# A decoder layer on eight cores: x loaded with the constants, attention scales spread, shuffled or repeated, the recurrence by tile, experts on centred x3

## The chip, the cores and the metric

One Trainium2 chip; all 8 cores run the same program, each on one of the 8 sequences of the batch. The time is the device time of the slowest core in microseconds (us). The engines of a core are PE (TensorE), ACT (ScalarE), DVE (VectorE), POOL (GpSimd) and SP (SyncE, which issues the loads here).

## The reference

One sequence is 128 rows of 256. Three parts stand in a row, each behind a layernorm and added to x:

```python
q, k, v = (xn @ (codes * repeat(scales, 32)) + b for each of q, k, v)      # 256 -> 16 heads of 128
attn = softmax(q k^T / sqrt(128)) v                                        # per head
x2 = x + attn @ (wo_codes * repeat(wo_scales, 32)) + bo
# recurrence over the 128 steps, per channel, with keys = layernorm(x2) and values = ctx
y_t = (sum of past e^k v decayed + e^(u+k_t) v_t) / (the same without v)
x3 = x2 + y
# experts on layernorm(x3): a shared one and 7 routed ones, top 3 by a softmax gate
out = x3 + sum_e weight_e * (silu(xn3 @ W1_e) * (xn3 @ Wg_e)) @ W2_e
```

The quantised attention weights come as codes and as scales, one scale for 32 rows. Everything is float32.

## The kernel before

The program is one list of instructions for each engine, ordered by hand, with semaphores between them. Attention goes through four groups of four heads (`GH`), 512 columns each. Weights are loaded as chunks of 128 x 1024 floats (512 KB): Q, K, V codes of a group are one chunk each, its output codes another. `LOADS` is the order of the attention chunks, 24 of them, then come 12 chunks of experts. SP issues all loads into 14 buffers (`w_st`) and waits for a buffer's last reader before it reuses it.

A chunk of codes is multiplied by its scales in one of two ways. For the eight chunks in `SPREADS`, TensorE spreads the few scale rows over the partitions with a 0/1 matrix (`spread_scales`, `spread`) into PSUM, and VectorE multiplies (`scale`, L518). The other chunks come with a second chunk of repeated scales (KS, VS, OS): VectorE (L522) or GpSimd (`scale`, L308) multiplies the two in SBUF.

TensorE has two forms of product. In the plain one (`project_T`, L750, and L805) both operands are float32 and each product is issued as two matmuls. In the split one (`split_mm`, L717) an operand is cut into a high and a low part in float32r, and three of the four combinations are added up. ScalarE makes the high part of a chunk by a cast (`high_part`, L378), GpSimd or VectorE the low part by a subtraction (`low_part`, L298 and L529). `PARTS` are the attention chunks that are split (V of all groups, outputs of groups 0 and 1); all expert chunks are split too. `LOW_POOL` and `LOW_VECTOR` say who takes which low part: 14 go to GpSimd, 5 (one of them a half) to VectorE.

A group runs as follows: Q and K projections, bias on VectorE (`biased`), scores (L768), row maximum (L540) and its scaled negative (L543), exponentials on ScalarE (L388), normalisation of the probabilities in SBUF (L551), transposes, attention (L784), output projection into one PSUM bank (`w_ps`). The work of group g-1 is woven into that of group g.

Layernorm is VectorE's statistics, GpSimd's power -1/2 (`rstd_of`, L292) and a product on VectorE (L496). The recurrence is two scans over both 128-channel tiles at once (L619, L624), sums and reciprocals on VectorE, then x3 = x2 + y on TensorE. x3 is normalised, transposed, split, and used by the gate and the experts. `keep_warm` (L813) issues 9, 18 and 9 matmuls whose result nobody reads, in three places of this stretch. The gate (`gate`, L655 to L675) is a chain of tiny VectorE instructions; `gated` makes the hidden tile of an expert (L683, L685), and up 0's hidden tile stands in VectorE's list between the second and the third part of the gate. The order of experts' steps is written out by hand:

```python
EXPERTS_TENSOR = "U0 U1 U2 T0 U3 D0 T1 U4 T2 D1 T3 D2 U5 T4 U6 U7 D3 T5 D4 T6 T7 D5 D6 D7".split()
EXPERTS_SCALAR = "t0 t1 t2 H0 t3 H1 t4 H2 H3 t5 H4 t6 t7 H5 H6 H7".split()
EXPERTS_VECTOR = "h1 L0 h2 h3 L1 L2 h4 L3 W4 h5 L4 h6 h7 L5 L6 L7".split()
```

U is an up projection (both halves of 256 columns), t its tanh, h the hidden tile, T its transposes, H and L their high and low parts, D the down projection, W a low part of a chunk.

## Time and profile before

| | |
|---|---|
| runs | 106.08, 108.68, 108.97 us; median 108.68 |
| profiled execution | 107.18 us, its span 104.9 us on core 3 |
| spans of the cores | 101.2 to 104.9 us |
| read from HBM, per core | 19.57 MB |
| busy share (page, core 6) | PE 81%, PEld 71%, DVE 79%, ACT 39%, POOL 50% |

The span goes from the first to the last instruction of a core; the time has the launch around it as well. PE is TensorE's matmuls, PEld its weight loads, which run beside them. A busy share is a mean over stages with different limits, so the stages are read one by one.

### The profile page before, as it was taken

The page shows a single profiled execution, that of the slowest core. Times are in us where ns is not written, and L with a number is a line of the kernel's source. Part 1 is how long each engine was busy: PE and PEld are TensorE (multiplying, and loading weights), DVE is VectorE, ACT ScalarE, POOL GpSimd, SP SyncE. Part 2 cuts the span into 40 slices and gives each one's busy share as a digit, 9 for nine tenths or more (in the row PEclk, how much of TensorE's full clock was granted, in tenths as well). Part 3 has the DMA queues.
Part 4 walks back from the last instruction along what each step waited for, and adds up shares of the span by engine and source line. Part 5 has one row for each costly group of instructions (what it writes and reads, how often), then busy time and mean ns, then how long its engine had stood idle before and what let it go on. Part 6 is the DMA issues. An engine that isn't in the chain of part 4 may idle for free.

```text
span 104.5 us, 1399 instructions; the slowest of 8 cores (101.2 to 104.9 us)
## 1 busy us (share of the span) xinstructions
PE 85.1 (81%) x470; PEld 73.9 (71%) x470; DVE 82.3 (79%) x122; ACT 40.3 (39%) x96; POOL 52.3 (50%) x41
## 2 busy tenths in 40 slices
PE   3932999999999599767999899992792099999990
PEld 3912799899999499657888588860580078988980
DVE  3079935997999999999878759599799999477531
ACT  5200440075097107740789089830451022322320
POOL 4048127208906993879217259299999960000000
PEclk9997559999999999999988888888568856888888
DMA  1779999999999999999899998000000000000001
GB/s 43 167 244 313 333 332 342 345 328 347 323 351 311 347 305 327 333 347 246 242 329 307 298 358 276 27 0 0 0 0 0 0 0 0 0 0 0 0 0 50
DMA packets 6053, 19.77 MB, mean 189 GB/s; under 512 B 800, under 2 KB 1312, under 8 KB 6048
## 3 DMA queue, kind: packets, MB, share of 16 engines
q1 hardware_dynamic: 6048, 19.70, 58.9%
q8 instruction: 3, 0.05, 0.2%
q14 instruction: 2, 0.02, 0.0%
HBM read 19.57 MB, written 0.13 MB: 189 GB/s over the span
## 4 chain that ended last, share of the span: by engine, by line
DVE 34%; PE 31%; DMA 15%; SPq 8%; issue 6%; ACT 3%; POOL 1%; DVEq 0%
DMA w_st<-weights 15%; PE w_ps L717 8%; PE bc_ps L717 5%; SPq L275 5%; PE bc_ps L813 5%; DVE oSl L564 3%; DVE w_s9l L529 2%; DVE w_s7l L529 2%; DVE x3Tl L642 2%; DVE r L665 2%; DVE w_st L522 2%; DVE front L667 2%; DVE front L666 2%; PE s_ps L768 2%; DVE w_st L518 2%
## 5 line engine op out<-in xcount | busy, mean ns | idle before, releaser
L388 ACT ACTIVATE probs<-s_ps,nmx 128x128 f32<-128x128 f32 x16 | 5.7, 366 | 19.1 <-DVE nmx L543 19.1
L308 POOL TENSOR_TENSOR w_st<-w_st 128x1024 f32<-128x1024 f32 (+1 forms) x5 | 11.1, 2220 | 1.8 <-DMA w_st<-weights 1.8
L813 PE MATMUL bc_ps<-sc,spread 128*128 128x512 f32 x36 | 10.5, 448 | 0.0
L750 PEld LDWEIGHTS q_ps<-xnf,w_st 128*128 128x128 f32 x64 | 9.5, 227 | 0.4
L750 PE MATMUL q_ps<-xnf,w_st 128*128 128x128 f32 x64 | 9.5, 311 | 0.0
L813 PEld LDWEIGHTS bc_ps<-sc,spread 128*128 128x128 f32 x36 | 7.8, 219 | 1.5
L750 PE MATMUL k_ps<-xnf,w_st 128*128 128x128 f32 x64 | 8.1, 280 | 0.0
L750 PEld LDWEIGHTS k_ps<-xnf,w_st 128*128 128x128 f32 x64 | 7.7, 197 | 0.1
L298 POOL TENSOR_TENSOR w_s2l<-w_st,w_s2h 128x1024 fp32r<-128x1024 f32 x2 | 5.7, 2866 | 3.6 <-ACT w_s2h L378 3.6
L298 POOL TENSOR_TENSOR w_s1l<-w_st,w_s1h 128x1024 fp32r<-128x1024 f32 x2 | 4.9, 2462 | 5.1 <-ACT w_s1h L378 5.1
L518 DVE TENSOR_TENSOR w_st<-w_st,bc_ps 128x512 f32<-128x512 f32 x10 | 6.4, 676 | 0.3 <-DMA w_st<-weights 0.3
L298 POOL TENSOR_TENSOR w_s0l<-w_st,w_s0h 128x1024 fp32r<-128x1024 f32 x2 | 4.7, 2360 | 2.9 <-ACT w_s0h L378 2.9
L292 POOL TENSOR_TENSOR rstd<-veps,mhalf 128x1 f32<-128x1 f32 x3 | 1.7, 557 | 8.9 <-DVE veps L492 8.9
L724 PE MATMUL t_ps<-ident,h 128*128 128x128 f32 x6 | 1.5, 331 | 4.8 <-DVE h L685 4.8
L469 ACT ACTIVATE th<-bc_ps 128x256 f32<-128x256 f32 x4 | 1.5, 385 | 9.6 <-DVE h L685 5.0
L298 POOL TENSOR_TENSOR w_s3l<-w_st,w_s3h 128x1024 fp32r<-128x1024 f32 x2 | 5.2, 2601 | 0.0
L817 PE MATMUL bc_ps<-ident 128*128 128x128 f32 x16 | 3.8, 431 | 1.7 <-POOL ident L314 1.7
L551 DVE TENSOR_TENSOR probs<-probs,rinv 128x512 f32<-128x512 f32 (+1 forms) x5 | 5.0, 1003 | 0.2
L522 DVE TENSOR_TENSOR w_st<-w_st 128x1024 f32<-128x1024 f32 x4 | 4.9, 1215 | 0.0
L805 PE MATMUL w_ps<-w_st,oT 128*128 128x256 f32 x16 | 4.7, 425 | 0.0
L817 PEld LDWEIGHTS bc_ps<-ident 128*128 128x128 f32 x16 | 3.5, 330 | 1.7 <-POOL ident L314 1.7
L298 POOL TENSOR_TENSOR w_s6l<-w_st,w_s6h 128x1024 fp32r<-128x1024 f32 x1 | 2.4, 2366 | 4.2 <-ACT w_s6h L378 4.2
(277 smaller groups left out, 245.6 us busy)
## 6 DMA issues: line engine op xcount, KB each, us to landing
w_st<-weights SPq DMA_DIRECT2D x36, 512.0 KB, 13.2
sc_raw<-scales SPq DMA_DIRECT2D x1, 256.0 KB, 3.1
row<-rows SPq DMA_DIRECT2D x1, 135.0 KB, 12.6
x<-x_in SPq DMA_DIRECT2D x1, 128.0 KB, 3.8
ctxT<-ctx_in SPq DMA_DIRECT2D x1, 128.0 KB, 15.2
out<-x SPq DMA_DIRECT2D x1, 128.0 KB, 1.8
cst<-consts SPq DMA_DIRECT2D x1, 33.0 KB, 6.6
```

The costliest lines, as they stand in the source:

```text
L275: sp.dma_start(stage(i)[:], weights[i]).then_inc(w_ld[i % STAGE], 16)
L298: pool.tensor_tensor(lo[:, at], whole(i)[:, at], hi[:, at].bitcast(F32), ALU.subtract).then_inc(w_lo_pool, 1)
L308: pool.tensor_tensor(w, w, stage(sc_)[:, at], ALU.mult).then_inc(done, 1)
L388: a = act.activation(probs[:, i, :], s_ps[:, i * S:(i + 1) * S], ACT.Exp, bias=nmx[:, i:i + 1], scale=SCALE, accum_out=rsum[:, i:i + 1])
L518: dve.tensor_tensor(half, half, spread_banks(c)[k][:], mult).then_inc(row_mul, 1)
L522: dve.tensor_tensor(stage(codes)[:], stage(codes)[:], stage(sc_)[:], mult).then_inc({K: k_mul, V: v_mul, O: o_mul}[m], 1)
L551: dve.tensor_tensor(probs[:, some], probs[:, some], each, mult).then_inc(p_norm, 1)
L717: mm = pe.matmul(out_, l[a], r[b], start=start and n == i == 0, stop=stop and n == len(passes) - 1 and i == len(pairs) - 1)
L750: mm = pe.matmul(ps[:, i * S:(i + 1) * S], w[:, at:at + DH], xnf[:, kt], start=kt == 0, stop=kt == KT - 1)
L805: mm = pe.matmul(w_ps[:, 0:D], oT[g % 2][:, i], w[:, at[i]:at[i] + D], start=False, stop=g == NG - 1 and i == GH - 1)
L813: pe.matmul(bc_ps[1][:], lhs, sc[:], start=True, stop=True)
L817: pe.matmul(bc_ps[1][:, 0:P], ident[:], ident[:], start=True, stop=True)
```

## The change

- Loads. x and the constants are one transfer, the first; the scales to be spread are 64 rows, loaded once, not twice. The bias and gate rows come repeated for all partitions. 14 scale rows per block of 32 partitions come in four small transfers (`shuf_rows`). There are 31 chunks, not 36, and 18 buffers.
- Scales. Six chunks are spread and multiplied by VectorE as before. Seven are shuffled: VectorE copies one row of each 32-partition block to the block's 32 partitions (`stream_shuffle`), half a chunk at a time, and GpSimd multiplies (V of group 3: into PSUM, and VectorE multiplies). Three keep a chunk of repeated scales, multiplied by GpSimd. `POOLED` is GpSimd's order.
- Products. Only V of group 2, all ups and the last four downs are split; all else is plain. GpSimd takes all 11 low parts, VectorE none.
- Attention. ScalarE adds the bias of Q for three groups and applies 1/sqrt(128); exponentials stay in PSUM, and the normalisation reads them there. x with its bias is added at the end of attention.
- Recurrence. Layernorm's scaling is the diagonal matrix with which TensorE transposes the centred x2. Scans, exponentials and products go tile by tile; TensorE adds the sums. TensorE also accumulates the transposed, centred x3 (`centre`), and the experts work on that: the missing factor rstd comes in later, in the tanh's scale (`half_r`), the gate's logits and the experts' weights (`half_r2`).
- Gate. Its intermediate tiles lie in PSUM (`gp`, `gb_ps`, `top`, `r2`), and up 0's hidden tile is made ahead of its second part.
- Warming matmuls: 8, 1 and 2, not 9, 18 and 9.

The diff, cut; declarations, buffers and the host's layout of arrays are left out:

```diff
+OVER = 4
+LOADS = [(0, Q), (0, K), (0, V), (1, Q), (1, K), (1, V), (2, Q), (2, K), (2, OVER + K), (2, V), (0, O),
+         (3, Q), (3, OVER + Q), (3, K), (1, O), (3, V), (2, O), (3, O), (3, OVER + O)]
 FFN = len(LOADS)
+SPREADS = [(0, Q), (0, K), (0, V), (1, Q), (1, K), (0, O)]
+SHUFFLES = [(1, V), (2, Q), (2, V), (3, K), (1, O), (2, O), (3, V)]
+SHUFS = 3
+POOLED = [(1, V), (2, Q), (2, K), (2, V), (3, Q), (3, K), (1, O), (2, O), (3, O)]
 NFFN = 3 * EXP // 2
-SPREADS = [(g, m) for g, m in LOADS if (m in (Q, K) and (g, KS) not in LOADS) or (g, m) in ((0, V), (NG - 1, Q))]
...
-EXPERTS_SCALAR = "t0 t1 t2 H0 t3 H1 t4 H2 H3 t5 H4 t6 t7 H5 H6 H7".split()
-EXPERTS_VECTOR = "h1 L0 h2 h3 L1 L2 h4 L3 W4 h5 L4 h6 h7 L5 L6 L7".split()
-WARM_START, WARM_X2, WARM_KEYS, WARM_Y = 8, 9, 18, 9
+EXPERTS_SCALAR = "P7 t1 P8 t2 H0 P9 t3 H1 t4 H2 H3 t5 H4 t6 t7 H5 H6 H7".split()
+EXPERTS_VECTOR = "h1 h2 h3 h4 h5 L4 h6 h7 L5 L6 L7".split()
+WARM_START, WARM_X2, WARM_OWN, WARM_REC = 7, 8, 1, 2
...
                 sp.dma_start(stage(i)[:], weights[i]).then_inc(w_ld[i % STAGE], 16)
-                if i == 0:
-                    sp.dma_start(cst[:], consts).then_inc(cst_ld, 16)
-                elif i == 4:
-                    sp.dma_start(row[:], rows.broadcast_to([P, R_ALL])).then_inc(row_ld, 16)
-                elif i == load_of(NG - 1, VS):
+                if i == load_of(1, K):
+                    sp.wait_ge(rows_clear, 1)
+                    for b in range(P // BLK):
+                        sp.dma_start(shuf_rows[b * BLK:b * BLK + 2 * len(SHUFFLES)], shuf_in[b]).then_inc(shuf_ld, 16)
+                elif i == load_of(1, O):
+                    sp.dma_start(row[:], rows).then_inc(row_ld, 16)
+                elif i == FFN - 1:
...
+            def multiply_shuffled(g, m):
+                c, n = load_of(g, m), SHUFFLES.index((g, m))
+                loaded(pool, c)
+                for k in range(2):
+                    pool.wait_ge(shuffled, 2 * n + k + 1)
+                    half, by = (t[:, k * HALF:(k + 1) * HALF] for t in (stage(c), shuf[n % SHUFS]))
+                    p = pool.tensor_tensor(half, half, by, ALU.mult)
+                p.then_inc(pool_mul, 1)
...
-            pool.tensor_tensor(spread[:, SPREAD_0:], spread_over(ident[:, SPREAD_0:P // 2], BLK),
-                               spread_over(ident[:, P // 2 + SPREAD_0:], BLK), ALU.add).then_inc(spread_rest, 1)
+            pool.wait_ge(ln_x, 1)
+            pool.tensor_tensor(spread[:, SPREAD_0:SPREAD_1], spread_over(ident[:, SPREAD_0:SPREAD_1], BLK),
+                               spread_over(ident[:, P // 2 + SPREAD_0:P // 2 + SPREAD_1], BLK),
...
+            multiply_shuffled(1, V)
+            multiply_shuffled(2, Q)
+            multiply(2, K)
+            multiply_shuffled(2, V)
+            multiply(3, Q)
+            low_part(0)
+            multiply_shuffled(3, K)
+            multiply_shuffled(1, O)
+            multiply_shuffled(2, O)
+            multiply(3, O)
+            low_parts(0, LOW_X2)
             rstd_of(1)
             pool.wait_ge(ctx_ld, 16)
-            pool.wait_ge(past_s, 1)
-            pool.tensor_tensor(seg(past_ev), seg(past_e), ctxT[:], ALU.mult).then_inc(past_v, 1)
-            pool.wait_ge(own_s, 1)
-            pool.tensor_tensor(own_ev[:], own_e[:], ctxT[:], ALU.mult).then_inc(own_v, 1)
+            for ct in range(KT):
...
+                pool.wait_ge(own_s, ct + 1)
+                pool.tensor_tensor(own_ev[:, ct], own_e[:, ct], ctxT[:, ct], ALU.mult).then_inc(own_v, 1)
             low_parts(LOW_X2, LOW_Y)
             rstd_of(2)
-            low_parts(LOW_Y, len(LOW_POOL))
+            low_parts(LOW_Y, EXP + DOWNS)
...
+            def shuffle(g, m, k):
+                n = SHUFFLES.index((g, m))
+                if n < SHUFS:
+                    dve.wait_ge(shuf_ld, 16 * (P // BLK))
+                else:
+                    dve.wait_ge(pool_mul, POOLED.index(SHUFFLES[n - SHUFS]) + 1)
+                dve.stream_shuffle(shuf[n % SHUFS][:, k * HALF:(k + 1) * HALF], shuf_rows[:],
+                                   [2 * n + k] * BLK).then_inc(shuffled, 1)
+            def shuffle_last(k):
+                n = SHUFFLES.index((3, V))
+                dve.stream_shuffle(bc_ps[k][:], shuf_rows[:], [2 * n + k] * BLK).then_inc(shuf_bank, 1)
+            def last_values():
+                c = load_of(3, V)
+                loaded(dve, c)
+                for k in range(2):
+                    dve.wait_ge(shuf_bank, k + 1)
+                    half = stage(c)[:, k * HALF:(k + 1) * HALF]
+                    dve.tensor_tensor(half, half, bc_ps[k][:], mult).then_inc(row_mul, 1)
...
-                need(dve, s_psum, g)
-                bias = spread_over(cst[:, at + GH * g:at + GH * (g + 1)], S)
-                dve.tensor_tensor(dst[:], heads(ps[:]), bias, add).then_inc(done, 1)
-            def softmax_max(g):
-                dve.wait_ge(s_psum, g + 1)
...
                 some = turn(n)[0]
                 dve.wait_ge(e_done, n + 1)
                 dve.reciprocal(rinv[:, some], rsum[:, some]).then_inc(r_inv, 1)
                 dve.wait_ge(r_inv, n + 1)
+                need(dve, t_psum, min(n, NG - 1))
                 each = spread_over(rinv[:, some], S)
-                dve.tensor_tensor(probs[:, some], probs[:, some], each, mult).then_inc(p_norm, 1)
+                at = s_ps[:] if n < NG - 1 else (s_ps, k_ps)[n - NG + 1][:, 0:HALF // 2]
+                at = at.rearrange("p (h c) -> p h c", h=some.stop - some.start)
+                dve.tensor_tensor(probs[:, some], at, each, mult).then_inc(p_norm, 1)
...
+            keys(0)
+            scale(1, Q)
+            softmax_max(0)
+            scale(1, K)
+            shuffle(1, V, 0)
+            shuffle(1, V, 1)
+            softmax_norm(0)
+            shuffle(2, Q, 0)
+            shuffle(2, Q, 1)
+            keys(1)
+            softmax_max(1)
+            outputs(0)
+            shuffle(2, V, 0)
+            softmax_norm(1)
+            shuffle(2, V, 1)
+            scale(0, O)
+            shuffle(3, K, 0)
+            keys(2)
+            shuffle(3, K, 1)
+            shuffle(1, O, 0)
+            shuffle(1, O, 1)
+            softmax_max(2)
+            outputs(1)
+            shuffle(2, O, 0)
+            softmax_norm(2)
+            shuffle_last(0)
+            shuffle_last(1)
+            last_values()
+            queries(3)
+            shuffle(2, O, 1)
+            keys(3)
+            softmax_max(3)
+            outputs(2)
+            softmax_norm(3)
+            softmax_norm(NG)
+            dve.wait_ge(row_ld, 16)
+            dve.tensor_tensor(x[:], x[:], row[:, R_BO:R_BO + D], add).then_inc(x_bo, 1)
+            outputs(NG - 1)
+            outputs(NG)
...
+            def centred():
+                dve.tensor_scalar(x2c, w_ps[:, 0:D], mv[:, 0:1], None, sub).then_inc(x2c_s, 1)
+            layernorm(1, w_ps[:, 0:D], centred, normalised=False)
+            dve.tensor_scalar(diag, ident[:], rstd[:], None, mult).then_inc(ln_x, 1)
+            keep(w_ps[:, 0:D], 1)
...
-            dve.tensor_tensor_scan(flat(sum_ev_ps), flat(decay_ps), flat(past_ev), 0.0, mult,
-                                   add).then_inc(sum_ev, 1)
-            dve.wait_ge(den_s, 1)
-            dve.reciprocal(dinv[:, 0], den_ps[:, 0]).then_inc(rec_s, 1)
-            dve.wait_ge(own_v, 1)
-            dve.wait_ge(sum_ev, 1)
-            dve.tensor_tensor(num_ps, before(sum_ev_ps), own_ev[:], add).then_inc(num_s, 1)
...
-                    dve.reciprocal(dinv[:, ct], den_ps[:, ct]).then_inc(rec_s, 1)
+                dve.wait_ge(past_s, ct + 1)
+                dve.tensor_tensor_scan(sum_e[:, ct], decay_ps[:, ct], past_e[:, ct], 0.0, mult,
+                                       add).then_inc(sum_e_s, 1)
+            for ct in range(KT):
...
-            layernorm(2, x3_ps, lambda: keep(x3_ps, 2), parts=[slice(kt * P, (kt + 1) * P) for kt in range(KT)])
-            low_part(LOW_VECTOR[3])
-            dve.wait_ge(x3_cp, KT)
-            dve.tensor_tensor(x3T[1][:], x3f[:], x3T[0][:].bitcast(F32), sub).then_inc(x3_lo, 1)
+            def x3_low():
+                dve.wait_ge(x3_hi, 1)
+                dve.tensor_tensor(x3T[1][:], tiles(x3T_ps), x3T[0][:].bitcast(F32), sub).then_inc(x3_lo, 1)
+            layernorm(2, x3_ps, lambda: keep(x3_ps, 2), x3_low, normalised=False)
+            dve.tensor_scalar(half_r[:], rstd[:], 0.5, None, mult).then_inc(half_s, 1)
+            dve.tensor_scalar(half_r2[:], rstd[:], rstd[:], 0.5, mult, mult).then_inc(half_s, 1)
...
                     then(dve.reciprocal(gr[:], gs[:]))
-                    then(dve.scalar_tensor_tensor(gb[:], gp[:], gr[:], row[:, R_BIAS:R_BIAS + NE], mult, add))
-                    other = gb[:].rearrange("p (o j) -> p o j", o=1).broadcast_to([P, NE, NE])
+                    for t in (gb_ps, gb[:]):
+                        then(dve.scalar_tensor_tensor(t, gp, gr[:], row[:, R_BIAS:R_BIAS + NE], mult, add))
+                    other = gb_ps.rearrange("p (o j) -> p o j", o=1).broadcast_to([P, NE, NE])
                     own = spread_over(gb[:], NE)
-                    then(dve.tensor_tensor(r2[:], other, own, ALU.is_equal))
+                    then(dve.tensor_tensor(r2, other, own, ALU.is_equal))
                     dve.tensor_tensor(front[:, :, 0:NE], other, own, ALU.is_gt).then_inc(front_s, 1)
-                    dve.tensor_tensor(front[:, :, NE:2 * NE], r2[:], tri[:], mult).then_inc(front_s, 1)
...
+            def project_v(g, between=lambda: None):
                 need(pe, v_done, g)
-                w = parts_of(c)
+                if g != SPLIT_GROUP:
+                    scaled(pe, g, V)
+                    w = stage(load_of(g, V))
+                    for kt in range(KT):
+                        mm = pe.matmul(v_ps[:], xnf[:, kt], w[:, kt * HALF:(kt + 1) * HALF], start=kt == 0,
+                                       stop=kt == KT - 1)
+                        if not kt:
+                            between()
...
-                if g:
-                    probs_T(g - 1)
-                else:
-                    spread_scales(g + 1, K)
+                if g == 0:
+                    spread_scales(1, Q)
+                    spread_scales(1, K)
+                    project_v(0, lambda: scores(0))
+                    continue
+                probs_T(g - 1)
                 if g > 1:
                     project_out(g - 2)
-                if g:
-                    scores(g)
-                    attend(g - 1)
-                    project_v(g)
-                    spread_scales(g + 1, K)
                 else:
-                    project_v(g, lambda n: n == 1 and scores(g))
+                    spread_scales(0, O)
+                scores(g)
+                attend(g - 1)
+                project_v(g)
...
-            transposes(k_ps, lambda kt: lnx[:, kt * P:(kt + 1) * P]).then_inc(keys_psum, 1)
+            for kt in range(KT):
+                mm = pe.matmul(k_ps[:, kt * P:(kt + 1) * P], x2c[:, kt * P:(kt + 1) * P], diag, start=True, stop=True)
+            mm.then_inc(keys_psum, 1)
...
+            keep_warm(WARM_OWN)
+            for ct in range(KT):
+                pe.wait_ge(own_s, ct + 1)
+                pe.matmul(den_ps[ct], ident[:], own_e[:, ct], start=True, stop=False)
+                pe.wait_ge(sum_e_s, ct + 1)
+                pe.matmul(den_ps[ct], ident[:], sum_e[:, ct, 0:S], start=False, stop=True).then_inc(den_psum, 1)
...
                 pe.wait_ge(y_s, ct + 1)
+                pe.wait_ge(centre_s, 1)
+                for kt in range(KT):
+                    mm = pe.matmul(x3T_ps[:, kt * P:(kt + 1) * P], centre[:, kt != ct], y[:, ct], start=False,
+                                   stop=ct == KT - 1, skip_group_check=True)
+                if ct == KT - 1:
+                    mm.then_inc(x3T_psum, 1)
+            for ct in range(KT):
                 mm = pe.matmul(x3_ps[:, ct * P:(ct + 1) * P], y[:, ct], ident[:], start=False, stop=ct == KT - 1)
             mm.then_inc(y_psum, 1)
-            keep_warm(WARM_Y)
-            for kt in range(KT):
-                pe.wait_ge(ln_x, 3 + kt)
-                pe.transpose(x3T_ps[kt], lnx[:, kt * P:(kt + 1) * P], ident[:]).then_inc(x3T_psum, 1)
```

## Rows read from the trace of the kernel before

**Rows 1.** Cores: span and mean granted TensorE clock (1 is full speed).

```profile
core 3: 104.9 us, clock 0.886
core 6: 104.5 us, clock 0.854
```

**Rows 2.** Chain that ended last, core 3: start, duration (us), engine, tile, line.

```profile
12.16 3.26 PE q_ps L750 x16
...
20.41 1.78 PE q_ps L750 x16
...
59.81 0.35 DVE st L487
...
90.46 1.40 PE q_ps L717 x6
...
91.85 0.22 PE v_ps L724 x2
92.07 0.71 PE w_ps L717 x6
...
102.36 0.42 DVE x L699
```

**Rows 3.** Timeline of core 3, gate: start, duration, instruction, idle before and its releaser.

```profile
76.25 0.16 DVE L660 RECIPROCAL gr<-gs 128x1 f32<-128x1 f32 x1 [0.46 <-ACT gp L464]
...
77.82 2.34 DVE L665 TENSOR_TENSOR r<-gb 128x49 f32<-128x49 f32 x1
...
84.69 0.41 DVE L683 SCALAR_TENSOR_TENSOR th<-th,q_ps 128x256 f32<-128x256 f32 x1
...
77.73 2.36 POOL L298 TENSOR_TENSOR w_s3l<-w_st,w_s3h 128x1024 fp32r<-128x1024 f32 x1
...
85.61 0.69 PE L724 MATMUL t_ps<-ident,h 128*128 128x128 f32 x2 [4.96 <-DVE h L685]
```

**Rows 4.** Timeline of core 3, other stretches, same columns.

```profile
7.19 2.52 DVE L496 TENSOR_SCALAR lnx<-x,mv,rstd 128x256 f32<-128x256 f32 x1 [0.67 <-POOL rstd L292]
...
26.96 1.46 DVE L543 TENSOR_SCALAR nmx<-mx 128x4 f32<-128x4 f32 x1
...
32.20 2.69 DVE L551 TENSOR_TENSOR probs<-probs,rinv 128x512 f32<-128x512 f32 x1
...
56.11 2.32 PE L805 MATMUL w_ps<-w_st,oT 128*128 128x256 f32 x10
...
70.97 0.72 PE L717 MATMUL q_ps<-w_s6h,x3Th 128*128 128x512 f32 x2
```

**Rows 5.** Timelines of core 4 (two rows) and core 7: scalings that wait for loads.

```profile
8.52 1.26 DVE L518 TENSOR_TENSOR w_st<-w_st,bc_ps 128x512 f32<-128x512 f32 x2
10.30 0.69 DVE L518 TENSOR_TENSOR w_st<-w_st,s_ps 128x512 f32<-128x512 f32 x1 [0.52 <-DMA w_st<-weights]
...
42.24 2.56 POOL L308 TENSOR_TENSOR w_st<-w_st 128x1024 f32<-128x1024 f32 x1 [2.23 <-DMA w_st<-weights]
```

**Rows 6.** DMA issues by line: count, size each, median us to landing.

```profile
w_st<-weights SPq DMA_DIRECT2D x36, 512.0 KB, 13.2
```

**Rows 7.** Groups by line and shape, core 3: busy us, mean ns | idle before.

```profile
L308 POOL TENSOR_TENSOR w_st<-w_st 128x1024 f32<-128x1024 f32 x3 | 7.6, 2531 | 2.4 <-DMA w_st<-weights 2.4
...
L540 DVE TENSOR_REDUCE mx<-s_ps 128x4 f32<-128x512 f32 x4 | 2.8, 690 | 2.0 <-PE s_ps L768 2.0
...
L627 DVE RECIPROCAL dinv<-bc_ps 128x128 f32<-128x128 f32 x1 | 0.9, 933 | 0.0
...
L496 DVE TENSOR_SCALAR lnx<-w_ps,mv,rstd 128x256 f32<-128x256 f32 x1 | 0.5, 544 | 0.4 <-POOL rstd L292 0.4
```

**Rows 8.** Stretches of core 3, then core 6; the third number from the right: granted clock.

```profile
35.00:44.00 9.00, 7.64 (x38) 7.13 (x39) 6.98 (x9) 2.12 (x10) 6.62 (x3) 0.62 1.01 350
...
86.00:104.50 18.50, 15.77 (x89) 14.17 (x87) 10.49 (x24) 4.22 (x12) 0.00 (x0) 0.79 0.02 7
```

**Rows 9.** Chain that ended last, core 6.

```profile
91.97 1.58 PE k_ps L717 x6
```

More of the change, by code:

```diff
@@ L77, in load_of, with expert_load, decoder_layer @@
     return LOADS.index((g, m))
[L80 to L81 removed]
+def expert_load(l):
+    return (UP_AT + DOWN_AT[-DOWNS:])[l]
 def down_load(e):
[L85 to L88 removed]
+    return DOWN_AT[e // 2]
+def decoder_layer(nc, x_in, scales_in, rows, shuf_in, ctx_in, weights, out):
     with ExitStack() as stack:
@@ L483, in _, with layernorm @@
             sub, mult, add = ALU.subtract, ALU.mult, ALU.add
-            def layernorm(k, rows_, meanwhile, first=lambda: None, parts=(slice(0, D),)):
+            def layernorm(k, rows_, meanwhile, first=lambda: None, normalised=True):
                 dve.bn_stats(st[:], rows_).then_inc(ln_st, 1)
@@ L494, in layernorm @@
                 dve.wait_ge(ln_rs, k + 1)
-                for some in parts:
-                    dve.tensor_scalar(lnx[:, some], rows_[:, some], mv[:, 0:1], rstd[:], sub, mult).then_inc(ln_x, 1)
+                if normalised:
+                    dve.tensor_scalar(lnx[:], rows_, mv[:, 0:1], rstd[:], sub, mult).then_inc(ln_x, 1)
             def keep(rows_, n):
@@ new lines, in last_values, with queries @@
+            def last_values():
+                c = load_of(3, V)
+                loaded(dve, c)
+                for k in range(2):
+                    dve.wait_ge(shuf_bank, k + 1)
+                    half = stage(c)[:, k * HALF:(k + 1) * HALF]
+                    dve.tensor_tensor(half, half, bc_ps[k][:], mult).then_inc(row_mul, 1)
+            def queries(g):
+                dve.wait_ge(q_psum, g + 1)
+                need(dve, s_psum, g)
+                bias = spread_over(bq[:, GH * g:GH * (g + 1)], S)
+                dve.scalar_tensor_tensor(qT[:], heads(q_ps[:]), SCALE, bias, mult, add).then_inc(q_done, 1)
@@ L857, in _ @@
             project_out(NG - 2, (1,))
+            pe.wait_ge(x_bo, 1)
+            pe.matmul(w_ps[:, 0:D], ident[:], x[:], start=False, stop=False)
             attend(NG)
@@ L886, in gate_logits @@
                 mm.then_inc(lg_psum, 1)
-            first = {"before": lambda kt: pe.wait_ge(x3_hi, kt + 1), "behind": lambda n: n == 0 and gate_logits()}
+            first = {"before": lambda kt: kt or pe.wait_ge(x3_hi, 1), "behind": lambda n: n == 2 and gate_logits()}
             def up(e):
-                c = NA + up_load(e)
+                c = SPLIT + e
                 pe.wait_ge(w_hi, c + 1)
```

565 lines of the change are left out of this document (264 added, 301 removed).

## The prediction

> **What bounds the kernel now.** I read the spans of the cores first [rows 1]: core 3 ends last at 104.9 us, core 6, the page's core, 0.4 us earlier. The profiled execution took 107.18 us, so 2.28 us lie around the span; the median of the runs, 108.68, is 1.4% above it.
>
> Then the chain that ended last, for the borders of the stages [rows 2]. On core 3 the first Q projection begins at 12.16 us, layernorm 2 at 59.81 (attention is over) and the last addition at 102.36; up projection 0 begins at 70.97 [rows 4]. So start and attention take 59.8 us, recurrence 11.2, gate and experts 31.4.
>
> Next, in that last stage, the engines side by side [rows 3]. A tiny product of the gate lasts 2.3 us, and ends when a GpSimd subtraction ends: 77.82 + 2.34 = 80.16 against 77.73 + 2.36 = 80.09; two more follow in the same way. The reciprocal at 76.25 and the 256-column product at 84.69, which reads PSUM, don't wait (0.16 and 0.41 us) although GpSimd is working. So a VectorE instruction with two tensors in SBUF waits for the GpSimd instruction in progress, and one with a PSUM operand does not. TensorE stands still for 4.96 us until the first hidden tile is there at 85.6. The same wait stands in attention: the first normalisation takes 2.52 us, a softmax product 2.69, a 128x4 product 1.46 [rows 4].
>
> Last, the loads [rows 5, 6]: 36 transfers of 512 KB. Core 4's first has landed by 8.5 us and its second at 10.3; core 7 waits until 42.24 for its twentieth: 18 chunks, with the row and context loads (another half), in 31.9 us, 1.73 us each. They delay attention here and there but aren't its only bound.
>
> **The change, part by part.** *Start.* Normalisation 0 no longer queues behind the 2.33 us spread, which now waits for it; that is about 2.1 us, and x, first in the queue, lands some 0.5 us sooner. What is late next is the first codes. Ahead of them lie 0.30 MB (x with constants, 64 rows of scales) in place of 0.39, so the first three land near 8.1, 10 and 12. The first scaling (1.26 us for two halves, rows 5) then ends at 9.4 and Q of group 0 starts, against 12.16: -2.7 us. The four small row transfers and the clearing of their tile stand in SP's and GpSimd's queues ahead of loads and of ident: some 2 us of issue on SP with many chunks in flight, 0.5 us on GpSimd before x is there. I take nothing; up to 2 us if the queue runs dry.
>
> *Loads.* 31 chunks in place of 36. The last of attention (number 18) lands at 10 + 17 x 1.73 + 0.8 = 40.2, the last of all near 61.5. Attention needs number 8 at 25, 12 at 30.4 and 15 at 37.9 in the walk below; they land at 22.5, 29.4 and 35: hidden, with 1 to 3 us to spare.
>
> *TensorE in attention.* A group of Q or K takes 1.78 us [rows 2]; fp32 outputs take 0.43 per head (ten half-products in 2.32 with the tail of the last, rows 4). Values by split took what an up takes, 1.40; unsplit they pass 512 columns at twice the 256-column price, 4 x 0.43 = 1.72, three times: +1.0 us. Outputs of two groups unsplit: +0.6. Two spreads fewer: -0.9. All: eight Q and K 14.2, scores, transposes and attend 8.9, values 6.6, outputs 6.9, three spreads 1.4, x 0.4: 38.4 us. From 9.4, with 1.5 us for the cold start (the first Q took 3.26), 49.3.
>
> *Who holds TensorE up there.* GpSimd now multiplies nine chunks and takes one low part, 10 x 2.36 to 2.5 us, and each shuffled 512-column half waits for VectorE. Two scalings, a max and two shuffles put its start at 20.4 and its end at 45.4, with no gap. I walked the queues: K of group 3 is scaled at 37.8, when Q of group 3 ends; outputs of group 1 at 40.3, 0.6 us late; scores of group 1 wait 0.8 us for keys behind two shuffles. Sum 50.7. A shuffle has no row; I take the 0.69 us of a 512-column VectorE instruction [rows 7], with the bounds 0.3 and 2.69 [rows 4]. The softmax product reads PSUM now and loses its 2.0 us wait. Chains have hops that I didn't count: the same sum for core 3 before gives 51 and it took 59.8. The stalls there that I can name (two such waits of 2 us, the cold stretch at 0.62, rows 8) have lost their cause, so I keep 1.8 us: attention ends at 52.5 against 59.8.
>
> *Recurrence.* Centring takes the normalisation's 0.54 us [rows 7]; diag and four products bring the keys at 2.35 us, 0.3 sooner. Halved scans pass as soon as one tile's exponentials are there, sums run on TensorE beside reciprocals (0.93 each, rows 7): the second y comes at 7.0. x3 is accumulated transposed on TensorE, so statistics, normalisation and transposes leave the path, and a product group (0.45) and a 256-column copy (0.4) remain: up 0 begins 8.0 us behind layernorm 2, not 11.2. -3.2 us. Of GpSimd's queue, the two low parts before rstd 1 end 0.9 us ahead of it, the two before rstd 2 only 0.1: up to 2.4 us if they slip.
>
> *Gate and experts.* All gate products get a PSUM operand: 15 instructions of 0.15 to 0.25 us. The first hidden tile comes 3.7 us behind up 0's start, where it took 14.6. TensorE's sequence: eight ups of 1.40, logits 0.45, eight transposes of 0.22, four unsplit downs of 0.86, four split ones of 0.71 [rows 2, 4]: 19.7 us without a gap. Low parts left for GpSimd behind rstd: six, 14.2 us, done 2 us before down 6 needs the last; VectorE's five are gone. So 19.7 us in place of 31.4.
>
> *Clock.* Core 6 was granted 0.79 in the experts [rows 8]; an up takes 1.58 us there against 1.40 [rows 9, 2]. Times 1.13, the 19.7 become 22.2. I take such a core for the slowest.
>
> *Sum:* 52.5 + 8.0 + 22.2, last addition and store 2.56 (102.36 to 104.9), around it 2.28: **87.5 us** against 107.18. At the ratio of the runs' median, 88.7; I say **88.5**. Core 3 at full clock would give 85.
>
> **A rule beside these rows.** The shuffle may wait or not: a reciprocal out of SBUF didn't, the 128x4 product did. The Trainium skill says that VectorE and GpSimd share a port pair as an exclusive lock, which an instruction with two SBUF inputs or in a two-port mode takes (SBUF — State Buffer, "SBUF: two separate sides"), and that a shuffle has only the one-element-per-cycle program (VectorE: DVE Perf Modes, "The perf-mode tier table"). By that rule shuffles never wait, and the last rival below falls; no row here shows one.
>
> **The rivals.** *The halved rstd waits.* half_r and half_r2 are products out of and into SBUF with one element, right behind rstd, when GpSimd starts its 2.36 us low parts. For it: the 128x4 product of the same kind took 1.46. Against: the one-element reciprocal took 0.16 beside GpSimd, and one element can't be halved; I take no wait. If each waits for a low part, the first hidden tile is 4.7 us late, 0.5 of it covered by ups 1 and 2: +4.2, **92.7**. The Trainium skill's condition for two ports is an outermost count that is even, or odd and equal on both sides (Vector Engine (DVE) Microarchitecture Reference, "5.1 Performance modes"). Read literally, one element meets it, and the time would be this rival's.
>
> *GpSimd bounds attention.* Its 25 us chain has no gap; with 2.83 us per multiplication (2.53 was the mean of three, rows 7) or a start 2 to 3 us later, attention ends 3 to 4 us later: **92**.
>
> *The gate keeps waiting*, that is, a PSUM operand doesn't free these small products: nine steps at 2.3 in place of 0.2 us, less the 10 that ups cover: **97.5**. The row at 84.69 speaks against it.
>
> *Every shuffle waits for a whole GpSimd instruction*, 2.0 us as the softmax product did, and keys, max and norms queue behind it. 14 x 2.0 = 28 us; VectorE has 32 us of other work and 12.5 us idle in attention's 44.5, so between 15.5 and 28 us reach the end: 104 to 116.5, in the middle **110**, slower than before. It decides from 0.9 us per shuffle on, below which the idle time holds it.
>
> **How the numbers follow.** Chances: forecast 0.48 (83 to 90), halved rstd 0.25 (91 to 94), GpSimd in attention 0.16 (90 to 96), gate 0.04, shuffles 0.04, under 83 (no slow clock, no stall) 0.03. The range **83 to 96** takes in the first three, with about 1 in 10 of theirs beyond it. A measurement of this kernel tells about 2% from no change, 106.5 to 110.9. Only the shuffle rival and mishaps beyond these cases reach so far: faster 0.95, same 0.03, slower 0.02.
>
> **What would show it.** First Q near 9.4 us, layernorm 2 near 52.5, up 0 8 us behind it, the end of the downs another 20 to 22; gate steps of 0.2 us; half_r at 0.15 (right) or over 2 us; shuffles at 0.7 beside a busy GpSimd; GpSimd without a gap from 20 to 45 us. Wrong it would be if VectorE still ends with GpSimd, if TensorE pauses for multiplied chunks for more than 4 us in sum, or if the clock drops to half in the recurrence, where 11 warming products are left of 36, and ups 0 to 2 take nearly twice as long.

## The result, and the profile after

The changed kernel takes 83.83 us (median of 4 runs, 83.67 to 84.0), the kernel before 107.76 (106.08 to 108.97, a fourth run at 106.84 among them): ratio 0.7875, interval 0.782 to 0.793. I had said 88.5, with 83 to 96 as the range. In some executions of either kernel, on other chips, two or more cores are granted about 0.81 for long stretches whatever the kernel (three of five executions of the changed kernel on one chip, which took 91.45 to 91.91 us), so the experiments below compare cores that are not held there.

The profiled execution took 83.81 us. First the cores (span and mean granted clock), which answer to [rows 1]: all are near full clock, core 6 too.

```profile
core 1: 81.2 us, clock 0.979
core 2: 81.9 us, clock 0.997
core 6: 80.0 us, clock 1.000
```

Core 2 ends last. Its chain (start, duration, engine, tile, line), the answer to [rows 2]:

```profile
1.23 4.14 DMA sc_raw<-scales_in
...
6.87 1.19 PE bc_ps L803 x2
...
10.20 3.21 PE q_ps L816 x16
...
18.73 1.78 PE q_ps L816 x16
...
23.21 0.66 issue
...
35.13 1.39 PE v_ps L783 x6
...
51.13 0.44 DVE st L523
...
57.89 0.30 DVE y L697
...
58.24 0.71 PE w_ps L955 x4
58.95 0.45 PE s_ps L960 x4
59.40 0.11 issue
59.50 1.62 PE q_ps L783 x6
...
77.16 2.16 PE w_ps L783 x18
...
79.34 0.42 DVE first L765
```

From 6.87 us to layernorm 2 the chain stays on TensorE but for one gap of 0.66 us, and again from up 0 to the last down. Part by part:

| part | predicted | measured, core 2 |
|---|---|---|
| first Q | 9.4 us | 10.20 (core 3: 9.99) |
| layernorm 2 | 52.5 | 51.13 |
| up 0 behind it | 8.0 later | 8.37 later |
| from up 0 to the last addition | 22.2 (19.7 at full clock) | 19.84 |
| last addition and store | 2.56 | 2.56 |
| around the span | 2.28 | 1.91 |

The gate on core 2 (timeline: start, duration, instruction, idle before), against [rows 3]. GpSimd subtracts all the time; the products that took 2.3 us take 0.2. The first hidden tile is there at 62.95, and its transposes follow 4.7 us behind up 0's start, not 14.6.

```profile
61.09 2.44 POOL L322 TENSOR_TENSOR w_s5l<-w_st,w_s5h 128x1024 fp32r<-128x1024 f32 x1
...
61.26 0.15 DVE L705 TENSOR_SCALAR half_r<-rstd 128x1 f32<-128x1 f32 x1 [0.46 <-POOL rstd L316]
61.33 0.20 DVE L706 TENSOR_SCALAR half_r<-rstd 128x1 f32<-128x1 f32 x1
...
63.59 0.22 DVE L731 TENSOR_TENSOR v_ps<-v_ps,gb 128x49 f32<-128x49 f32 x1
63.84 0.21 DVE L732 TENSOR_TENSOR front<-v_ps,gb 128x49 f32<-128x49 f32 x1
63.97 0.20 DVE L733 TENSOR_TENSOR front<-v_ps,tri 128x49 f32<-128x49 f32 x1
...
64.18 0.38 PE L790 MATMUL t_ps<-ident,h 128*128 128x128 f32 x2
```

Attention, same core and columns: GpSimd is busy from 20.60 to 44.83 us, shuffles run beside it in 0.73 to 0.77 us, and the softmax product takes 0.69 (2.69 in [rows 4]).

```profile
20.60 4.97 POOL L337 TENSOR_TENSOR w_st<-w_st,shuf 128x512 f32<-128x512 f32 x4 [9.90 <-DVE shuf L557]
...
21.18 0.69 DVE L606 TENSOR_TENSOR probs<-s_ps,rinv 128x512 f32<-128x512 f32 x1
...
22.44 0.76 DVE L557 STREAM_SHUFFLE shuf<-shuf_rows 128x512 f32<-128x512 f32 x1
...
32.63 2.38 POOL L322 TENSOR_TENSOR w_s0l<-w_st,w_s0h 128x1024 fp32r<-128x1024 f32 x1
...
42.48 2.35 POOL L344 TENSOR_TENSOR w_st<-w_st 128x1024 f32<-128x1024 f32 x1
```

### The profile page after: what moved, and what is told of

Same layout as the page of the kernel before. It is cut to its first block, busy times and chain, and to the rows that moved or that the text cites. A ratio compares the mean times of both kernels' runs of the same rounds, so it can differ in the third digit from the quotient of the medians.

```text
span 81.2 us, 1366 instructions; the slowest of 8 cores (79.2 to 81.9 us)
## 1 busy us (share of the span) xinstructions
PE 73.2 (90%) x445; PEld 63.0 (78%) x445; DVE 52.1 (64%) x130; ACT 36.1 (44%) x97; POOL 55.8 (69%) x53
## 4 chain that ended last, share of the span: by engine, by line
PE 79%; DVE 7%; DMA 5%; issue 2%; ACT 1%; POOL 1%; SPq 0%; DVEq 0%
PE q_ps L816 11%; PE k_ps L816 9%; PE w_ps L870 9%; PE bc_ps L783 7%; PE v_ps L826 6%; DMA sc_raw<-scales_in 5%; PE w_ps L1008 4%; PE s_ps L843 4%; PE t_ps L860 4%; PE q_ps L783 4%; PE k_ps L783 4%; PE w_ps L783 4%; DVE dinv L694 2%; PE bc_ps L803 2%; PE v_ps L783 2%
## 5 line engine op out<-in xcount | busy, mean ns | idle before, releaser
L337 POOL TENSOR_TENSOR w_st<-w_st,shuf 128x512 f32<-128x512 f32 x12 | 15.0, 1280 | 8.9 <-DVE shuf L557 8.8
L430 ACT ACTIVATE s_ps<-s_ps,nmx 128x128 f32<-128x128 f32 x14 | 4.7, 339 | 11.8 <-DVE nmx L589 9.3
L557 DVE STREAM_SHUFFLE shuf<-shuf_rows 128x512 f32<-128x512 f32 x12 | 8.5, 746 | 0.0
L870 PE MATMUL w_ps<-w_st,oT 128*128 128x256 f32 x32 | 7.9, 379 | 0.0
L344 POOL TENSOR_TENSOR w_st<-w_st 128x1024 f32<-128x1024 f32 x3 | 7.1, 2360 | 0.0
L870 PEld LDWEIGHTS w_ps<-w_st,oT 128*128 128x128 f32 x32 | 5.7, 190 | 1.0 <-issue 0.5
L826 PE MATMUL v_ps<-w_st,xnf 128*128 128x512 f32 x12 | 5.8, 593 | 0.0
L421 ACT ACTIVATE qT<-q_ps,bq 128x128 f32<-128x128 f32 x12 | 3.4, 369 | 4.8 <-PE q_ps L816 4.8
L843 PEld LDWEIGHTS s_ps<-kT,qT 128*128 128x128 f32 x28 | 3.7, 191 | 1.7 <-issue 1.6
L843 PE MATMUL s_ps<-kT,qT 128*128 128x128 f32 x28 | 3.8, 277 | 0.7 <-issue 0.7
L1008 PE MATMUL w_ps<-w_st,oT 128*128 128x256 f32 x16 | 4.1, 379 | 0.0
```

What stands on the lines that cost most here:

```text
L337: p = pool.tensor_tensor(half, half, by, ALU.mult)
L344: pool.tensor_tensor(stage(c)[:], stage(c)[:], stage(by)[:], ALU.mult).then_inc(pool_mul, 1)
L430: a = act.activation(at, at, ACT.Exp, bias=nmx[:, i:i + 1], accum_out=rsum[:, i:i + 1])
L557: dve.stream_shuffle(shuf[n % SHUFS][:, k * HALF:(k + 1) * HALF], shuf_rows[:], [2 * n + k] * BLK).then_inc(shuffled, 1)
L826: mm = pe.matmul(v_ps[:], xnf[:, kt], w[:, kt * HALF:(kt + 1) * HALF], start=kt == 0, stop=kt == KT - 1)
L843: mm = pe.matmul(scores_at(g, i), qT[:, i], kT[:, i], start=True, stop=True)
```

## The experiments

Of twelve kernels, five undo, delay or take out one thing of the changed kernel, one is that kernel again, two try to better it, three put parts of the change alone into the kernel before, and one measures tiny instructions.

**The gate back in SBUF.**

```diff
-        gp, gb_ps, top = (v_ps[:, i * 8:i * 8 + NE] for i in range(3))
-        r2 = v_ps[:, 32:32 + NE * NE].rearrange("p (i j) -> p i j", i=NE)
+        gp, top = (sb(n, [P, NE])[:] for n in ("gp", "top"))
+        r2 = sb("r2", [P, NE, NE])[:]
...
-                    for t in (gb_ps, gb[:]):
-                        then(dve.scalar_tensor_tensor(t, gp, gr[:], row[:, R_BIAS:R_BIAS + NE], mult, add))
...
+                    then(dve.scalar_tensor_tensor(gb[:], gp, gr[:], row[:, R_BIAS:R_BIAS + NE], mult, add))
```

> The changed kernel with the gate's intermediates back in SBUF (four tiles: the softmax numerators, the biased gate, the equality matrix, the masked gate); all else as changed. Theory (a VectorE instruction with two SBUF tensors waits for the GpSimd instruction in progress): five steps of the gate each end with a low part, where they took 0.2 us; the first ends at about 63.5, the fifth at 72.9 us; the second hidden tile comes at 73.7 in place of 65.4, TensorE stands still for some 8 us before the second pair of transposes. Time 92 us, up to 95 if the clock is low for some microseconds behind the pause. Rival (the gate became short because the first hidden tile stands ahead of it and VectorE has fewer low parts, not because of PSUM): the steps stay below 0.4 us and the time within 1 us of 83.8.

Measured: 98.8 to 101.0 us, set by cores 4 to 7, whose mean granted clock is 0.89 to 0.91 in the profiled execution. Cores 0 to 3 span 91.7 to 94.2 us there, where the next two kernels have 81.3 to 83.3 on the same cores of that chip. Core 3, timeline:

```profile
63.62 2.39 DVE L730 TENSOR_TENSOR r<-gb 128x49 f32<-128x49 f32 x1
66.04 2.27 DVE L731 TENSOR_TENSOR front<-gb 128x49 f32<-128x49 f32 x1
68.23 2.37 DVE L732 TENSOR_TENSOR front<-r,tri 128x49 f32<-128x49 f32 x1
...
70.92 1.93 DVE L737 SCALAR_TENSOR_TENSOR top<-g,gp 128x7 f32<-128x7 f32 x1
...
73.29 1.87 DVE L740 TENSOR_SCALAR we<-top,gr,half_r 128x7 f32<-128x7 f32 x1
...
65.89 2.35 POOL L322 TENSOR_TENSOR w_s7l<-w_st,w_s7h 128x1024 fp32r<-128x1024 f32 x1
...
76.18 0.69 PE L789 MATMUL s_ps<-ident,h 128*128 128x128 f32 x2 [9.35 <-DVE h L750]
```

Each long step ends with a low part (66.04 + 2.27 = 68.31 against 65.89 + 2.35 = 68.24). TensorE stands still for 9.35 us and is granted 0.50, the lower of its two levels (1.2 of 2.4 GHz), from 70 to 78 us, which costs some 1.5 us more: from up 0's start (59.54 here, 59.50 on core 2 of the changed kernel) the last addition comes at 90.27 in place of 79.34, 10.9 us later. The theory holds. Of the five steps that I counted the first, gb, had only 0.25 us to wait (it took 0.48); one more waited than I counted: we, a product over seven columns with SBUF on both sides, which has one SBUF tensor and not two.

**The probabilities back in SBUF** (exponentials written to their SBUF tile, normalised there).

```diff
-                    a = act.activation(at, at, ACT.Exp, bias=nmx[:, i:i + 1], accum_out=rsum[:, i:i + 1])
+                    a = act.activation(probs[:, i, :], at, ACT.Exp, bias=nmx[:, i:i + 1], accum_out=rsum[:, i:i + 1])
...
-                dve.tensor_tensor(probs[:, some], at, each, mult).then_inc(p_norm, 1)
+                dve.tensor_tensor(probs[:, some], probs[:, some], each, mult).then_inc(p_norm, 1)
```

> The changed kernel with the exponentials written to SBUF and normalised there in place, as before the change. Theory: the three 512-column normalisations of groups 0 to 2 rise from 0.69 to between 1.3 and 2.7 us, as GpSimd multiplies without a gap; TensorE has 0.4 us of slack behind the first and some 2.7 behind the two others, but the shuffles queue behind them too: 1 to 2 us more, 85 to 86 us. Rival (that wait was hidden, the softmax product in PSUM is worth nothing now): 83.5 to 84.2.

Measured: 87.05 to 90.16 us, set by cores 4 to 7 (clock 0.93), so the stage is compared on cores 0 to 3. Core 2, timeline:

```profile
27.20 1.78 DVE L605 TENSOR_TENSOR probs<-probs,rinv 128x512 f32<-128x512 f32 x1
...
29.71 1.28 POOL L337 TENSOR_TENSOR w_st<-w_st,shuf 128x512 f32<-128x512 f32 x1 [1.28 <-DVE shuf L558]
...
38.64 2.05 PE L815 MATMUL k_ps<-xnf,w_st 128*128 128x128 f32 x16 [0.39 <-POOL w_st L337]
```

The products rose to 1.24, 1.78 and 0.92 us, a shuffle queued behind one let GpSimd stand for 1.28 us, and TensorE waited for GpSimd. From first Q to layernorm 2, cores 0 to 3 took 41.8 to 42.1 us, against 40.1 to 42.1 (mean 41.0) for the same cores of the kernels above and below, whose attention is the changed kernel's: about 0.9 us, under the 1 to 2 I expected and no more than what cores differ by. All four cores show GpSimd's pause (1.27 to 1.29 us) and TensorE's wait for it (0.39 to 0.41), so the wait is there; its size stays uncertain, as four of the eight cores compared with were granted about 0.81 for some microseconds more of the stage.

**No warming products in the recurrence.**

```diff
-WARM_START, WARM_X2, WARM_OWN, WARM_REC = 7, 8, 1, 2
+WARM_START, WARM_X2, WARM_OWN, WARM_REC = 7, 0, 0, 0
```

> The changed kernel without its 11 warming products in the recurrence (they compute nothing that is read). Theory of the clock (a TensorE that stands still is granted the lower of its levels afterwards): the products of the recurrence and the first ups run at half speed, up 0 to 2 take nearly 2.8 us in place of 1.4: 2 to 4 us more, 86 to 88. Rival (VectorE paces the stage and the clock stays up): 83.5 to 84.2.

Measured: 86.95 to 89.28 us, in five of six executions set by cores 4 to 7 again (clock 0.92 to 0.93), so these times don't speak for the 86 to 88 of the theory. TensorE stood still for 2 us behind layernorm 2, yet on cores 0 to 3 the granted clock stayed at 1.00 from 48 to 62 us, and up 0 started 8.37 to 8.39 us behind the statistics, as with the products. On these cores the clock theory fell. On cores 5 and 7, held at 0.81 before, the clock fell to 0.54 and 0.50 after the same pause, on cores 4 and 6 it did not: the theory comes back further down.

**GpSimd later**: one more product of 128x1024, on a tile of its own, behind its first multiplication.

```diff
+            pool.memset(extra[:], 1.0).then_inc(extra_s, 1)
             multiply_shuffled(1, V)
+            pool.wait_ge(extra_s, 1)
+            pool.tensor_tensor(extra[:], extra[:], extra[:], ALU.mult)
             multiply_shuffled(2, Q)
```

> The changed kernel with one more GpSimd product of 128x1024 (on ones, in a tile of its own) behind its first multiplication, so 2.3 us more in its chain of attention. Theory (GpSimd ties with TensorE there: by the trace its low part for the values of group 2 ends 0.2 us before they start, the keys' codes of group 3 end 0.7 us ahead, outputs 0.5 us): 2 us more, 85.5 to 86.5, and TensorE pauses at the values of group 2 and waits for GpSimd. Rival (TensorE alone bounds attention, GpSimd has slack): within 0.5 us of the changed kernel.

**Loads later**: 896 KB more per core, into tiles nobody reads.

```diff
                 if i == load_of(1, K):
+                    for t in extra:
+                        sp.dma_start(t[:], weights[i][:, 0:t.shape[1]]).then_inc(extra_ld, 16)
```

> The changed kernel with 0.92 MB more to load into tiles nobody reads, in the queue behind the fifth chunk; at 1.73 us per 512 KB that is 3.0 us later for all later chunks. Theory of the prediction (loads are hidden by 1 to 3 us): most is covered; the repeated scales for the queries of group 3, needed at 30.3 us, come about 2 us late and hold GpSimd's chain: 1 to 2.5 us more, 85 to 86.3. Rival (loads have more spare than 3 us): within 0.5 us of the changed kernel.

**The changed kernel again**, beside these two.

> The changed kernel as it is, as the base for the others on the same chip. Spans of 79 to 82 us and 83.8 us where no core is granted less than full clock; where a die is held at 0.81 in stretches, its TensorE-bound stages last up to 1.2 times as long, and cores 0 to 3 are to be compared.

Measured on one chip: the median span of the cores granted 0.99 or more is 80.5 us for the changed kernel (29 cores), 82.1 with GpSimd later (24), 83.05 with loads later (24). The executions with every core at 0.95 or more took 83.96 and 85.63 us for the changed kernel, 85.18 with GpSimd later (a little under the 85.5 to 86.5 expected) and 86.5 to 87.2 with loads later; by these times alone GpSimd later is not told apart. The stage from first Q to layernorm 2 of the profiled executions is clearer: 40.3 us, 42.1 and 42.8 (means of the cores at 0.95 or more), and behind layernorm 2 all three agree within 0.1. So 1.9 us of GpSimd work (its row says 1.90, not the 2.3 that I expected) costs 1.6 to 1.8, and an estimated 3.0 us of loads (at 1.73 us per 512 KB) cost 2.5 to 2.6, at or a little above the top of my 1 to 2.5. The chain of core 5 with GpSimd later runs through GpSimd and back to TensorE:

```profile
22.97 2.40 POOL w_st L338 x2
25.38 0.05 issue
25.43 2.37 POOL w_st L345
27.80 0.04 issue
27.84 2.06 PE k_ps L820 x16
...
32.55 2.37 POOL w_s0l L323
34.91 0.04 issue
34.96 0.74 PE v_ps L787 x2
```

With loads later, on core 1, GpSimd waits for the repeated scales of groups 2 and 3 (timeline):

```profile
26.44 2.36 POOL L347 TENSOR_TENSOR w_st<-w_st 128x1024 f32<-128x1024 f32 x1 [0.62 <-DMA w_st<-weights]
...
32.30 2.37 POOL L347 TENSOR_TENSOR w_st<-w_st 128x1024 f32<-128x1024 f32 x1 [1.02 <-DMA w_st<-weights]
```

Attention of the changed kernel is thus balanced within some 0.4 us: TensorE sets its end, with GpSimd and the loads right behind.

**Two tries at a better one.** Both load the scales ahead of x and take the keys of group 1 ahead of a shuffle; the second also warms longer at the start and not in the recurrence.

```diff
+            sp.dma_start(sc_raw[:], scales_in).then_inc(scales_ld, 16)
             sp.dma_start(first[:], x_in).then_inc(x_ld, 16)
-            sp.dma_start(sc_raw[:], scales_in).then_inc(scales_ld, 16)
...
             shuffle(2, Q, 0)
+            keys(1)
             shuffle(2, Q, 1)
 
-            keys(1)
```

> The changed kernel with the scales first in SP's queue and x second, VectorE's low part of the scales ahead of layernorm 0, the spread for the first keys ahead of the transposes of x, and the keys' bias of group 1 ahead of one shuffle. Theory (from its first spread on TensorE is never idle in attention, so what starts earlier ends earlier): the scales land 1.3 us sooner, first Q at 8.5 to 9 us in place of 9.5 to 10.3, and the pause of 0.66 us ahead of the scores of group 1 is gone: 1.3 to 2 us less, 81.8 to 82.5. Rival (chunks and GpSimd then set the pace of attention): at most 0.6 us less.

> The kernel of the run before it called improved, with 13 warming products of TensorE at the start in place of 7 and none in the recurrence. Theory (the slowest cores are those whose TensorE stands still between the warming products and the first spread, and then does its first spreads and Q at half speed; the recurrence keeps its clock without help): first Q takes 1.8 to 2.0 us on every core, no core's mean clock is under 0.99, and the slowest core ends near 80.5 us: 82.3 to 83.0, against 83.8 for the changed kernel. Rival (the slow cores are late for another reason, their loads): 83.7 to 84.2.

Measured: 84.21 us (83.71 to 85.36), ratio 0.784 (0.776 to 0.792), and 83.36 us (83.09 to 84.39), ratio 0.774 (0.758 to 0.790): neither is told apart from the changed kernel's 0.7875. The first try's rival was right by the time; the second's 83.36 lies between its theory and its rival. In the first try's profiled execution the scales landed sooner, first Q came at 8.3 to 9.4 us on six cores, and the pause of 0.66 us is gone on all eight. But the stage from first Q to layernorm 2 got no shorter without it (40.4 us on the six, 40.2 in the changed kernel), and cores 2 and 4 waited 2.6 and 2.3 us for a scaled first chunk and took 3.75 us for Q at a granted clock of 0.50. In the second try's profiled execution Q took 2.02 us on all eight cores, as its theory said, but waits for its first chunk too, latest on core 4, where it lands at 8.4 us:

```profile
8.40 1.28 DVE L549 TENSOR_TENSOR w_st<-w_st,bc_ps 128x512 f32<-128x512 f32 x2 [1.29 <-DMA w_st<-weights]
...
9.83 2.02 PE L817 MATMUL q_ps<-xnf,w_st 128*128 128x128 f32 x16 [1.75 <-DVE w_st L549]
```

And its recurrence, without warming products, did not keep its clock: after the same pause of 1.99 us core 1 was granted 0.50 from 52 to 54 us; core 0 stayed at full clock. Core 1, timeline:

```profile
50.74 0.95 PE L930 MATMUL k_ps<-lnx,probs 128*128 128x128 f32 x4 [1.99 <-DVE lnx L680]
```

and its windows (busy time of PE, PEld, DVE, ACT, POOL, then granted clock, DMA share, GB/s):

```profile
52.00:54.00 2.00, 2.00 (x10) 1.91 (x9) 1.38 (x4) 2.00 (x7) 1.76 (x5) 0.50 1.02 307
```

Four of eight cores took 9.3 to 9.5 us between the statistics of layernorms 2 and 3, the other four 8.3. With the products all 24 cores of the changed kernel, of the same again and of the first try took 8.3. So eleven products that cost nothing on the path guard 1.1 us, on some cores.

**Parts alone, in the kernel before.** The gate in PSUM; the exponentials in PSUM; both.

```diff
-                    then(dve.scalar_tensor_tensor(gb[:], gp[:], gr[:], row[:, R_BIAS:R_BIAS + NE], mult, add))
+                    for t in (gb_ps, gb[:]):
+                        then(dve.scalar_tensor_tensor(t, gp, gr[:], row[:, R_BIAS:R_BIAS + NE], mult, add))
...
-                dve.tensor_tensor(probs[:, some], probs[:, some], each, mult).then_inc(p_norm, 1)
+                need(dve, t_psum, min(n, NG - 1))
+                dve.wait_ge(e_done, n + 1 + (n == NG - 1))
+                dve.tensor_tensor(probs[:, some], heads(s_ps[:])[:, some], each, mult).then_inc(p_norm, 1)
```

> The kernel before with one part of the change alone: the gate's intermediates in PSUM. Theory: the five steps that took 1.3 to 2.4 us take 0.2; the first hidden tile comes 7 us sooner, TensorE's pause of 5 us ends and the ups behind it run at full clock: 5 to 6.5 us less, 101 to 103.5. Rival (order and low parts, not PSUM): within 1 us of the kernel before.

> The kernel before with one other part alone: the exponentials stay in PSUM and are normalised from there. Theory (the normalisation's wait for GpSimd was on attention's path in the kernel before): the 512-column product falls from 2.7 to 0.7 us in three groups, attention ends 2 to 4 us sooner, 104 to 106.5 where the kernel before takes 108.3. Rival (VectorE's other waits and the loads take the time up): within 1 us of the kernel before.

> The kernel before with both parts together: the gate's intermediates in PSUM, and the exponentials normalised from PSUM. Theory (two separate stages, each with its own waits, so the gains add up): 0.925 times 0.970 of the kernel before, 96.5 to 98.5 us where it takes 108.5; what remains to 83.8 is then start, loads, recurrence and the work itself. Rival (TensorE's late low parts or loads in between give back one of the two): 99.5 or more.

Measured: gate 100.74 us, ratio 0.925 (0.911 to 0.938); exponentials 105.16, ratio 0.970 (0.955 to 0.986); both 100.45 (100.0 to 102.12), against 108.8, 108.7 and 108.3 for the kernel before. These are times of the slowest cores, whose starts and clocks differ, so I took the stages of the profiled executions too, as means over the cores that are not held lower. From layernorm 2 to the end: 45.0 us in the kernel before, 38.1 with the gate in PSUM, 44.8 with the exponentials, 38.3 with both. From first Q to layernorm 2: 46.8 in the kernel before, 45.6 with the exponentials, 45.5 with both. So the gate alone brings 6.9 us, a little more than I said. The exponentials bring 1.2 to 1.4 by these means, not the 3.2 that their ratio suggests, and not to a few tenths: single cores lie between 44 and 51 us, and the kernel with the gate alone, whose attention is that of the kernel before, has 47.4. My premise for them was wrong as well. On none of the eight cores did three softmax products wait in the kernel before: one waited on five cores (2.65 to 2.78 us), none on the other three, and the other 512-column products took 0.69. Both gains are there in the third kernel, each in its stage, and 108.3 less the two is 100.1, near the 100.45 measured; the lower forecast came from multiplying the ratios.

From this kernel to the changed one the same means gain 1.2 us ahead of first Q, 5.3 from there to layernorm 2 and 7.5 behind it. No experiment takes these apart; how the start, the loads, the shuffled scales and the recurrence share them is read from the traces alone.

**What waits for GpSimd.** Six instructions behind the gate, from a constant row in SBUF to a tile nobody reads.

```diff
+            def ts(n, at):
+                dve.tensor_scalar(pr[:, at:at + n], row[:, 0:n], 0.5, None, mult)
...
+            def tt(n, at):
+                dve.tensor_tensor(pr[:, at:at + n], row[:, 0:n], row[:, 8:8 + n], add)
...
+            for i, (f, n) in enumerate(((ts, 1), (tt, 1), (ts, 2), (ts, 3), (ts, 8), (tt, 7))):
+                f(n, 8 * i)
```

> The changed kernel with six tiny VectorE instructions from constants in SBUF to a tile nobody reads, behind the gate, while GpSimd subtracts: a product with a constant over 1, 2, 3 and 8 columns, a sum of two tensors over 1 and 7 columns. Theory (a product with a constant waits for GpSimd from two columns on, a sum of two SBUF tensors whatever its size): the product over 1 column takes 0.15 us, each of the others ends with a GpSimd low part. Rival (what waits is decided by an even number of columns, or by a size from which it pays): the products over 2 or 3 columns, or the sum over one, take 0.2 us. No time is compared.

Core 0, timeline (L764 is the product with a constant, L767 the sum of two tensors; the three products over 2, 3 and 8 columns stand in one row):

```profile
64.65 0.15 DVE L764 TENSOR_SCALAR pr<-row 128x1 f32<-128x1 f32 x1
64.72 0.41 DVE L767 TENSOR_TENSOR pr<-row 128x1 f32<-128x1 f32 x1
65.06 6.99 DVE L764 TENSOR_SCALAR pr<-row 128x2 f32<-128x2 f32 x3
71.96 2.38 DVE L767 TENSOR_TENSOR pr<-row 128x7 f32<-128x7 f32 x1
...
62.72 2.40 POOL L323 TENSOR_TENSOR w_s6l<-w_st,w_s6h 128x1024 fp32r<-128x1024 f32 x1
```

One column times a constant: 0.15 us. The sum over one column ends with the low part, 65.13 against 65.12. The three products take 2.33 us each, a low part's length, odd width or even. So it is on six of the eight cores. On cores 2 and 3 the three take 2.48 us together: one waited 2.33 us, and the two around it, each issued as one low part ended and the next began, took 0.15. What waits, waits for a GpSimd instruction in progress. The theory holds with that addition.

## Why the prediction was right, and where it was not

The range took in 83.83 with 0.8 us to spare: clock, attention, launch and the ratio to the median were all priced too high, and only the recurrence too low.

*The gate* was right, step and size: steps of 0.2 us, no pause of TensorE, and undone it costs 10.9 us, of which 9.35 are the wait and some 1.5 the lower clock behind it.

*The halved rstd* was right: 0.15 and 0.20 us right behind rstd, with a low part in progress. The Trainium skill's condition in "5.1 Performance modes" (Vector Engine (DVE) Microarchitecture Reference) agrees with the probe for 2, 3 and 8 columns, which waited. It speaks of the outermost dimension that isn't one ("most-non-unit-major"), and one element has none, so my literal reading, by which one element meets it, was a misreading; the 0.15 us agree with the Trainium skill's own words. That rival, 92.7, falls.

*The shuffles* were right: 0.73 to 0.77 us, no wait for GpSimd, where I took 0.69 between 0.3 and 2.69. By the Trainium skill's port lock (SBUF — State Buffer, "SBUF: two separate sides") and its one-element-per-cycle program for shuffles (VectorE: DVE Perf Modes, "The perf-mode tier table") they never wait; the trace agrees, and the rival of 110 us falls.

*The clock* is the step that failed: "Core 6 was granted 0.79 in the experts ... I take such a core for the slowest." No core was in this execution, and from up 0 to the last addition it took 19.84 us, my 19.7 at full clock. That is 2.4 of the 3.7 us between the sum and the profiled time. I read two cores of one execution as a property of the kernel. Whether a core is held is not in the kernel: on a chip where some were, they cost 7.5 to 8 us (91.45 to 91.91 against 83.96) and not 2.4, so the size of the term was off as well.

*Attention* was mis-sized by 1.4 us. GpSimd's gapless stretch (20.4 to 45.4 predicted, 20.60 to 44.83 measured) and the pause ahead of scores 1 (0.8; 0.66) came out, but first Q came 0.8 late, since the scales took 4.14 us to land and the spreads ahead of it 0.43 us each (0.23 later, at 15.67). From first Q on it took 40.9 us where the walk gave 41.3; the 1.8 us that I "kept" for uncounted hops were not there. My reason for the kernel before being 8.8 us above its own walk was weak: of the softmax products only one waited on that core (2.69; the others 0.69), and that wait is worth 1 to 2 us there. What the rest was I have not isolated; five chunks fewer is a candidate, as delayed loads now come through nearly in full (2.6 of an estimated 3.0 us).

*GpSimd in attention* did not bound it, but only just: of 1.9 us more, 1.6 to 1.8 came through. "Hidden, with 1 to 3 us to spare" was too kind to the loads.

*The recurrence* took 8.37, not 8.0: the second y came 7.05 us behind layernorm 2 (7.0 said), but its product group, the copy and their hops took 1.3 us where I had 0.85 (the group 0.71, not 0.45). The low parts ahead of rstd 2 ended 0.2 us behind its input, without cost on TensorE's path.

*The ratio to the median* added 1.0 us; 1.91 us around the span, not 2.28, took 0.4 off. The last addition and the store came as said.

## What to carry to other kernels

Before adding up what a busy engine costs, ask which instructions of its neighbour wait for it: a PSUM operand for one side of a tiny product took 6.9 us out of the gate and experts of the kernel before, without one instruction fewer. Take such a wait out where the bounding engine waits for its result; the same wait in attention was worth 1 to 2 us. Price the steady clock from cores that are not held, and give a core that is held lower a rival with a chance of its own, not a term of the sum.
